# The broadcast of the softmax bias, made at the end of the statistics instead of at the start of the attention

**Profiler page.** One profiled execution on the slowest core, in us unless ns is written; L12 is line 12 of the kernel. 1 busy time (PEld: TensorE's weight loads), 2 busy tenths in 40 slices (PEclk: granted clock), 3 DMA queues, 4 the chain that ended last, 5 costly groups with the idle time before them and its releaser, 6 DMA issues.

```text
span 5972.4 us, 50053 instructions; the slowest of 8 cores (5888.2 to 5972.4 us)
## 1 busy us (share of the span) xinstructions
PE 3762.5 (63%) x14288; PEld 1380.4 (23%) x14288; DVE 2387.3 (40%) x3426; ACT 1203.1 (20%) x2078; POOL 163.4 (3%) x193
## 2 busy tenths in 40 slices
PE   1766555444555555555455489999948688688552
PEld 0222111111111111111111134444423233233220
DVE  3003666666666666554333345555500000001223
ACT  0112333333333333322222211111100000000000
POOL 1000000000000000000011000000000000000000
PEclk9988766666666666667777799999979777878775
DMA  5344433334333333104777588898764544544444
GB/s 91 83 93 125 104 101 99 92 87 95 87 85 85 85 86 85 30 23 74 116 106 120 91 218 229 227 229 227 213 198 132 162 129 125 165 126 135 141 137 143
DMA packets 744520, 743.20 MB, mean 124 GB/s; under 512 B 270777, under 2 KB 598458, under 8 KB 731966
## 3 DMA queue, kind: packets, MB, share of 16 engines
q1 hardware_dynamic: 465502, 504.04, 30.4%
q0 software_dynamic: 214240, 101.73, 13.2%
q10 hardware_dynamic: 64512, 134.25, 6.7%
HBM read 638.14 MB, written 134.22 MB: 129 GB/s over the span
## 4 chain that ended last, share of the span: by engine, by line
PE 44%; DMA 26%; DVE 13%; issue 8%; ACT 6%; another core or an unknown queue 2%; SPq 1%; ACTq 1%; DVEq 0%; POOL 0%; POOLq 0%
PE pH L205 15%; PE pY L205 13%; DMA hs<-h_d 8%; PE pA L205 7%; PE pS L205 5%; DMA wo_s<-woT 4%; DMA abuf<-w2T 3%; DVE dsum L683 3%; ACT expb L654 3%; DMA abuf<-w1T 2%; DMA outT<-outt 2%; PE pV L205 2%; DMA qsw<-kf 2%; DMA qsw<-qf 2%; DMA x_d<-x1f 2%
## 5 line engine op out<-in xcount | busy, mean ns | idle before, releaser
L205 PE MATMUL pY<-hs,w2r 128*128 128x512 bf16 x4096 | 1048.4, 416 | 423.4 <-DMA hs<-h_d 421.2
L205 PE MATMUL pH<-x1bf,w1q 128*128 128x512 bf16 x4096 | 886.4, 380 | 60.2 <-DVE w1q L990 60.2
L205 PE MATMUL pV<-expb,vh_s 128*128 128x512 bf16 x640 | 313.4, 490 | 817.6 <-DVE expb L664 642.3
L205 PEld LDWEIGHTS pY<-hs,w2r 128*128 128x128 bf16 x4096 | 406.9, 104 | 1064.9 <-issue 897.6
L205 PEld LDWEIGHTS pH<-x1bf,w1q 128*128 128x128 bf16 x4096 | 401.3, 98 | 546.5 <-issue 64.8
L1184 DVE TENSOR_TENSOR z2t<-z2t,x1r 128x512 f32<-128x512 f32 x64 | 44.3, 692 | 941.3 <-ACT z2t L1180 882.6
L683 DVE TENSOR_TENSOR dsum<-dsum,expb 128x512 f32<-128x512 f32 x512 | 349.6, 687 | 79.2 <-ACT expb L654 67.2
L205 PE MATMUL pA<-att_s,wo_s 128*128 128x512 bf16 x1024 | 291.4, 449 | 131.0 <-DMA wo_s<-woT 131.0
L205 PEld LDWEIGHTS pV<-expb,vh_s 128*128 128x128 bf16 x640 | 64.0, 100 | 1189.9 <-issue 1189.8
L205 PE MATMUL pS<-wv_s,x_bf 128*128 128x512 bf16 x1024 | 240.3, 389 | 152.9 <-DMA wv_s<-wvT 152.9
L1022 DVE SCALAR_TENSOR_TENSOR w2qs<-w2b,t_t,a2b 128x2048 bf16<-128x2048 f32 x64 | 150.5, 2352 | 401.9 <-DMA w2q_d<-w2qs 401.4
(11 more groups left out here) (165 smaller groups left out, 3202.9 us busy)
## 6 DMA issues: line engine op xcount, KB each, us to landing
hs<-h_d SPq DMA_DIRECT2D x1024, 128.0 KB, 2.4
abuf<-w1T SPq DMA_DIRECT2D x256, 256.0 KB, 3.1
abuf<-w2T SPq DMA_DIRECT2D x256, 256.0 KB, 3.9
w1b<-w1T SPq DMA_DIRECT2D x64, 1024.0 KB, 12.4
w2b<-w2T SPq DMA_DIRECT2D x64, 1024.0 KB, 7.4
wo_s<-woT POOLq DMA_DIRECT2D x64, 512.0 KB, 8.1
h_d<-hb ACTq DMA_DIRECT2D x64, 512.0 KB, 8.8
w2q_d<-w2qs ACTq DMA_DIRECT2D x64, 512.0 KB, 10.0
```

Of the source, the lines that this page charges most:

```text
L205: e.matmul(o, l, r, start=a, stop=b, skip_group_check=True)),
```

**Old kernel.**

| what | value |
|---|---|
| time, median of 2 runs | 6168.37 us (6164.15 to 6172.6) |
| the profiled execution's own time | 5974.0 us |
| its span on the slowest core (core 1) | 5972.4 us |
| spans of the 8 cores | 5888.2 to 5972.4 us |
| mean granted TensorE clock of core 1 | 0.784 |
| busy share: TensorE, VectorE, ScalarE | 63%, 40%, 20% |
| chain that ended last: TensorE, DMA, VectorE, issue, ScalarE | 44%, 26%, 13%, 8%, 6% |
| ScalarE waiting for the copy `nB`, 15 times | 376.0 us |

**Reference program.**

```python
def _L0_attn_ref(x, Wq, bq, Wk, bk, Wv, bv, Wo, bo):
    ...
    Q, K, V = (proj(Wq, bq), proj(Wk, bk), proj(Wv, bv))
    Q = _apply_rope(Q, cos, sin)
    K = _apply_rope(K, cos, sin)
    scores = jnp.einsum('bhqd,bhkd->bhqk', Q, K) * (1.0 / math.sqrt(D_K))
    scores = jnp.where(causal[None, None], scores, -jnp.inf)
    probs = jax.nn.softmax(scores, axis=-1)
    att = jnp.einsum('bhqk,bhkd->bhqd', probs, V)
    ...
x = _layernorm(x + attn(x)); x = _layernorm(x + ffn(x))
# ffn: w_q = sign(w) * (|w| >= 0.7 * mean|w|), gelu between the two products
```

**Change tried.** The broadcast product and its copy move from the start of `emit_attn(h)` to the end of `emit_stats(h)`. In program order they then stand ahead of the projections of head h+1 instead of behind its rope.

```diff
@@ emit_stats @@
         buf("tm1").used(sv, sv.v)
-        head_state[h]["NEGB"] = sv.v
+        NEGB = sv.v
+        MM(pB[:, 0:1], c_ones1[:], negb2[hp][:], [(sv, NEGB), CONST] + buf("pB").take(),
+           True, True)
+        buf("negb2_%d" % hp).used(st, st.v)
+        P.op("vector", (lambda e, hp=hp: e.tensor_copy(nB128[hp][:], pB[:, 0:1])),
+             deps=[(st, st.v)] + buf("nB128_%d" % hp).take(), inc=sv)
+        buf("pB").used(sv, sv.v)
+        head_state[h]["NBB"] = sv.v
@@ emit_attn @@
         KROPE = head_state[h]["KROPE"]
-        NEGB = head_state[h]["NEGB"]
-        MM(pB[:, 0:1], c_ones1[:], negb2[hp][:], [(sv, NEGB), CONST] + buf("pB").take(),
-           True, True)
-        buf("negb2_%d" % hp).used(st, st.v)
-        P.op("vector", (lambda e, hp=hp: e.tensor_copy(nB128[hp][:], pB[:, 0:1])),
-             deps=[(st, st.v)] + buf("nB128_%d" % hp).take(), inc=sv)
-        buf("pB").used(sv, sv.v)
-        NBB = sv.v
+        NBB = head_state[h]["NBB"]
```

**Effect.** Run time went up by 0.83%.

The changed kernel is 0.83% slower: ratio to before 1.0083, 95% interval 1.0057 to 1.0109. On the 5974 us of the profiled execution of before that is about 50 us, 34 to 65.

What follows compares the result with a forecast made beforehand. VectorE and its hand-overs were taken to set the pace in the attention stage of 16 heads. Cost 63 us less gain 33 us gave 30 us, 6168 + 30 = 6198 us; predicted 6197 us, within 6150 to 6240 in 8 of 10 cases.

Steps and rivals of the forecast that it cites:

- 4.2 us later ... fifteen heads: 63 us: Between statistics and next projection on TensorE: the broadcast waits for negb, so each projection starts 4.2 us later, 63 us.
- about 2.2 us for each of the 15 heads ... 33 us: Start of attention: with the bias early, the first mask starts right behind the rope, saving about 2.2 us a head, 33 us.
- the longer stretch at the low clock: TensorE after the new pause: a longer stretch at the low clock would add some time; no size given.
- the stream of |w1| and |w2| tiles absorbs the pause: Projections, strongest rival: where the |w| stream limits them it absorbs the pause, leaving only the gain, 6135 us; no separate chance.
- 6168 + 30 = 6198 us: Whole kernel: base time of 6168 us plus 30 us net loss (63 us cost less 33 us gain) gives 6198 us.

**Why the prediction was right in the mechanism and wrong in the microseconds.**

The main cause of the loss is that TensorE, which takes its instructions in order, now stands still ahead of the next head's projections until the softmax bound of the head just finished (negb) is computed: 61.4 us of waiting for negb in 16 places, against 4.0 us in one place before. Product and copy moved together made the kernel 0.83% slower. With only the product at that place, the stage of the heads (from the first bound to the last, mean of 8 cores) took 68.9 us more than before; with the pair put behind two projection blocks it took 30.8 us less; with the pair at the very place of the change, but with an input and a bank that were ready, 17.1 us less.

**The cost, "4.2 us later ... fifteen heads: 63 us", was right and a little small.** This was the later start of each projection behind the wait for the bound. It moved by 65.9 us over 15 passes, of which about 57 us are the new waiting and 8 us the pair's own 0.55 us, and the 16 products behind it took 5.7 us more: 71.6 us to the first eviction. The forecast named the longer stretch at the low clock, but gave it no price.

**The gain, "about 2.2 us for each of the 15 heads ... 33 us", held.** This was the first mask right behind the rope, once the bias is early. It came 34.7 us earlier over 15 passes, 2.3 us each, by table load and exponential taken out from between rope and mask. The 25 us that ScalarE waited per head were no measure of it, since the masks wait behind the rope on VectorE in either kernel.

**That the stream of |w1| and |w2| tiles absorbs the pause was left as a rival, and it fell.** With only the product moved, a pass grew by 4.52 us where the projections sum such tiles and by 5.09 us where they don't, so the pause stayed; the difference of 0.6 us is within the scatter of single passes.

**The step that failed is "6168 + 30 = 6198 us".** The 30 us are borne out: the stage of the heads rose by 32.8 us in the mean over cores. The term that was mis-sized is the time that they were added to. The forecast took 6168 us for it, from two timings of 6164 and 6173 us; all 17 timings of before run from 5910 to 6209 us with a median of 6065.05 us, and the profiled execution took 5974.0 us. The changed kernel's median is 5985.99 us, outside the stated range of 6150 to 6240 us and below the 6168 us, although the kernel is slower. The 194 us between the profiled execution and the two timings were over 6 times the forecast effect, and the forecast passed over them. Where in such a spread a median of few timings falls is chance: the changed kernel's own 18 run from 5952 to 6214 us, so the same forecast could have met its time by luck. A range that was to hold the time had to be as wide as that spread.

**The size came out at 0.83% where the forecast had 30 / 6168 = 0.49%.** The stage of the heads explains 33 us of the 50 (34 to 65) on the mean core, and 52 us between the slowest cores of the two profiles (2152.2 against 2099.8). Whether the rest is the choice of the slowest core or chance stays open. One trace a kernel can't find it in the other stages: the feed-forward part, whose code is the same in all five kernels, took 2444 to 2477 us in the mean of the cores, a spread of 32 us. The ratios of the two parts measured alone, 1.0108 with only the product moved and 0.9926 with the pair behind two blocks, agree with their stages (68.9 and 30.8 us of 5974 are 1.15% and 0.52%) within their intervals.

The Trainium skill, in "ScalarE: Activation LUTs", section "What ACT_TABLE_LOAD costs", gives a switch of tables as 1283 ns of load and about 1380 ns of drain, 2.66 us in all. The load agrees to the digit. The drain does not show here: in the wait for negb the load began at 1455.24 us and the root at 1456.54 us, 1.30 us for the switch. As an estimate by the page's sum the pause would be 1.4 us longer each time; the measurement decides.

**What to carry to other kernels.**

An instruction moved earlier on an in-order engine gives its consumer a head start and makes everything behind it on its own engine wait for its inputs: ask first when the last input is ready, and put it behind as much independent work as covers that. Here two blocks of products, 8.5 us, cover a 4 us chain through two other engines, and 30.8 us of the 34.7 us gain are left. A long wait in a table is worth only what stands between its end and the next wait that would take its place: 25 us a head brought 2.3. And for a change of half a per cent the stage is to be compared, by marks that both traces have, and absolute forecasts need the spread of the base as well as the effect.

**What the runs showed of the hardware.**

The start of the projection is slower behind the float32 pair even where there is no pause. The windows view of TensorE over the first 5 us of a projection (window, length, busy us, granted clock, DMA share, GB/s), before:

```profile
1428.10:1433.10 5.00, 5.00 (x19) 0.73 0.03 5
1571.10:1576.10 5.00, 5.00 (x17) 0.70 0.01 2
1284.90:1289.90 5.00, 5.00 (x19) 0.75 0.01 3
```

after:

```profile
1457.60:1462.60 5.00, 5.00 (x18) 0.70 0.17 57
1602.30:1607.30 5.00, 4.67 (x12) 0.50 0.17 56
1307.90:1312.90 5.00, 4.67 (x12) 0.50 0.22 56
```

and with the pair in the same place and nothing to wait for:

```profile
1437.10:1442.10 5.00, 5.00 (x13) 0.50 0.04 5
```

In the three windows of before the clock rose from 1.2 GHz (0.50) to its upper level within the 5 us, the mean being 0.70 to 0.75; after the change it stayed at 1.2 GHz throughout in two of the three, and in the one without the wait too. These are single passes, and passes differ. Over the passes but the first, 14 on each of the 8 cores:

| first 5 us of a projection | mean granted clock | passes at 0.50 throughout, of 112 | first product to first eviction, us |
|---|---|---|---|
| before | 0.67 | 2 | 5.39 |
| after | 0.60 | 26 | 5.77 |
| only the product moved | 0.58 | 32 | 5.85 |
| same place, nothing to wait for | 0.61 | 37 | 5.73 |
| pair behind two blocks | 0.69 | 1 | 5.29 |

In the 8 us ahead of these windows the mean granted clock is 0.50 in all five kernels. Where it stays there for the 5 us more, the stretch to the eviction takes 6.3 to 6.5 us, in the other passes 5.3 to 5.7 us. So the later rise of the clock goes with the pair between the statistics and the projection, with the pause of 3.8 us or without it; which property of the pair does it wasn't tried. It is 0.4 us a head, 6 us in all.

The Trainium skill says in "TensorE: Matmul & The Clock Gate", section "Architectural detail: the array is 16× 32×32, not 1× 128×128", that TensorE's queue can pull weight loads ahead of matmuls in flight. No run here shows it for this pause, as the kernel issues its wait for the semaphore as an instruction of its own, ahead of the product. The first weight load of the projection starts at 1457.61 us, behind the product that waited, and even that product's own weight load, which reads only the constant row of ones, starts at 1457.10 us, after negb is done at 1456.98.
